# Cross-attention kernel: moving three small transposes in TensorE's order, and a copy on ScalarE with them

**Profiler page.** One profiled execution on the slowest core, in us unless ns is written; L12 is line 12 of the kernel. 1 busy time (PEld: TensorE's weight loads), 2 busy tenths in 40 slices (PEclk: granted clock), 3 DMA queues, 4 the chain that ended last, 5 costly groups with the idle time before them and its releaser, 6 DMA issues.

```text
span 244.7 us, 5757 instructions
## 1 busy us (share of the span) xinstructions
PE 220.2 (90%) x1802; PEld 192.6 (79%) x1802; DVE 172.4 (70%) x496; ACT 134.3 (55%) x456; POOL 56.6 (23%) x147
## 2 busy tenths in 40 slices
PE   2997694789999999999999999999999999999783
PEld 2975692569977997799779978898889887987682
DVE  2337887448795878587868877697859785878542
ACT  2384016175657474748473866387446845664760
POOL 6302307203320333031403060216012600210010
PEclk9999977599999999999999999999999999999999
DMA  7952038994004400251014200520062002000001
GB/s 174 285 176 67 5 120 224 198 198 148 3 1 125 131 25 0 74 154 52 1 55 159 60 0 31 184 60 0 27 188 60 0 27 80 0 0 29 27 3 54
DMA packets 11773, 19.60 MB, mean 80 GB/s; under 512 B 1438, under 2 KB 7934, under 8 KB 11758
## 3 DMA queue, kind: packets, MB, share of 16 engines
q1 hardware_dynamic: 11199, 18.27, 26.9%
q10 hardware_dynamic: 558, 1.14, 1.9%
HBM read 14.16 MB, written 2.62 MB: 69 GB/s over the span
## 4 chain that ended last, share of the span: by engine, by line
PE 65%; DVE 14%; ACT 12%; issue 4%; POOL 2%; DMA 1%; DVEq 0%; SPq 0%; POOLq 0%; ACTq 0%
PE bank_a L1064 11%; PE bank_d L1259 11%; ACT probs L639 9%; PE scores L1216 6%; PE turned L1059 5%; PE bank_d L1064 5%; PE bank_a L1146 4%; PE bank_d L1059 4%; PE scores L1188 3%; PE bank_d L1111 3%; PE bank_d L1312 2%; PE scores L1059 2%; DVE neg_max L825 2%; DVE k_last L812 2%; PE turned L1204 2%
## 5 line engine op out<-in xcount | busy, mean ns | idle before, releaser
L639 ACT ACTIVATE probs<-scores,neg_max 128x124 f32<-128x124 f32 x128 | 44.6, 375 | 10.2 <-DVE neg_max L825 10.2
L825 DVE TENSOR_REDUCE neg_max<-scores 128x4 f32<-128x512 f32 (+1 forms) x64 | 41.4, 677 | 6.2 <-PE scores L1216 4.0
L628 ACT ACTIVATE probsT<-turned 128x512 f32<-128x512 f32 x32 | 17.4, 594 | 28.8 <-PE turned L1204 28.8
L1259 PE MATMUL bank_d<-v_sb,probsT 124*128 124x40 f32 x256 | 30.6, 278 | 0.0
L1259 PEld LDWEIGHTS bank_d<-v_sb,probsT 124*128 124x128 f32 x256 | 30.4, 192 | 0.0
L1064 PE MATMUL bank_a<-xT_r,wq_r 128*120 128x256 f32 (+1 forms) x192 | 26.7, 288 | 1.6 <-DVE xT_r L764 1.6
L639 ACT ACTIVATION_READ_ACCUMULATOR probs<-scores,neg_max 128x1 f32 x128 | 27.9, 218 | 0.0
L1064 PEld LDWEIGHTS bank_a<-xT_r,wq_r 128*120 128x120 f32 (+1 forms) x192 | 23.5, 179 | 3.3 <-issue 3.1
L544 ACT ACTIVATE probsT<-turned 124x512 f32<-124x512 f32 x32 | 17.5, 597 | 12.9 <-PE turned L1059 12.9
L1216 PE MATMUL scores<-k_blocks,qT 120*128 120x372 f32 (+2 forms) x96 | 24.6, 394 | 0.0
L1312 PE MATMUL bank_d<-wout_r,hsT_r 128*128 128x320 f32 x128 | 22.9, 319 | 1.0 <-DVE hsT_r L923 1.0
(11 more groups left out here) (130 smaller groups left out, 417.0 us busy)
## 6 DMA issues: line engine op xcount, KB each, us to landing
xT<-in_x_cols SPq DMA_DIRECT2D x8, 384.0 KB, 4.1
x_h<-in_x_heads SPq DMA_DIRECT2D x8, 360.0 KB, 3.6
x_sb<-in_x SPq DMA_DIRECT2D x8, 320.0 KB, 3.2
vw_stack<-vw_part SPq DMA_DIRECT2D x16, 160.0 KB, 6.2
out<-out_sb SPq DMA_DIRECT2D x16, 160.0 KB, 1.8
ctxT<-in_ctx_cols SPq DMA_DIRECT2D x8, 256.0 KB, 4.1
wq<-in_Wq ACTq DMA_DIRECT2D x1, 528.0 KB, 10.4
wqT<-in_WqT ACTq DMA_DIRECT2D x1, 506.2 KB, 7.0
```

The costliest lines, as they stand in the source:

```text
L628: nc.scalar.activation(probsT[:, 4 * half:4 * half + 4, :], turned[half].rearrange("k (h q) -> k h q", h=4), ACT.Exp) \
L639: last = nc.scalar.activation(probs[:, h, 0:keys], scores[half][:, k * keys:(k + 1) * keys], ACT.Exp, bias=neg_max[:, h:h + 1], accum_out= ...
L825: v.tensor_reduce(neg_max[:, 4 * half:4 * half + 4], scores[half][:, 0:4 * keys].rearrange("q (h k) -> q h k", h=4), AX.X, ALU.max, negate ...
L1259: last = mm(dst[:, h * D:(h + 1) * D], probsT[0:keys, h, :], v_sb[0:keys, at.par, b, h * D:(h + 1) * D], start=True, stop=True)
```

**Old kernel.**

| what | value |
|---|---|
| median of three runs | 245.96 us (245.5 to 246.05) |
| the profiled execution's own time | 246.47 us |
| its span in the trace | 244.7 us |
| PE busy | 220.2 us (90%) |
| DVE busy | 172.4 us (70%) |
| ACT busy | 134.3 us (55%) |
| POOL busy | 56.6 us (23%) |
| chain that ended last, by engine | PE 65%, DVE 14%, ACT 12%, issue 4% |

**Reference program.**

```python
enc, ca = ctx[:, :124, :], ctx[:, 124:, :]
hs     = mha(x @ Wq, enc @ Wk, enc @ Wv)
ca_q1  = einsum('btc,th->bch', ca, Wq_ca)[:, indices, :]   # 192 channels picked down to 128
ca_hs1 = mha(ca_q1, x, x)
ca_hs2 = mha(ca_hs1 @ Wq, ca @ Wk_ca, ca @ Wv_ca)
out    = (hs + ca_hs2) @ Wout + b_out + x
```

**Change tried.** Three things are moved; no arithmetic changes.

1. In all pairs but the last, TensorE turns the second sequence's tiles (`turn_tiles(at, 1)`) behind the third unit's probabilities (`turn_probs(unit(at, 2))`) and no longer ahead of them.
2. The extra probabilities of a pair are turned (`turn_probs3`) within the last `weigh` of the pair before, right behind `turn_stack`, and no longer in the pair's own start. ScalarE copies them out (`copy_probs3`) ahead of `high_ctx` and of the turned exponentials, and no longer behind them.
3. In the last pair, TensorE weighs the second tiles ahead of the second projection and turns them in the middle of it (after the fourth of its eight matmul steps). ScalarE copies them ahead of the third unit's exponentials, and VectorE finishes the second output behind the second normalisation. The bank order of the last pair follows: PV1 comes before out1.

```diff
 def of_d(end, front):
-    return (end * ["hsT0"] + ["PV0"] + end * ["out0"] + front * ["KT2"] + end * ["out1"] + ["PV1"]
-            + front * ["KT01"] + front * ["MsT"] + ["PV2", "PV3"])
+    out1 = end * ["out1"]
+    return (end * ["hsT0"] + ["PV0"] + end * ["out0"]
+            + (["KT2"] + out1 + ["PV1", "KT01", "MsT"] if front else ["PV1"] + out1)
+            + ["PV2", "PV3"])
@@ ScalarE, body
                 if not first:
                     values_before(at, 0)
                     values_before(at, 1)
+                    copy_probs3(at)
                 if more:
                     high_ctx(at)
                 exps_turned(unit(at, 0))
                 if not first:
                     high_hidden(at, 0)
-                    copy_probs3(at)
                 copy_tiles(at, 0)
                 if not first:
                     high_hidden(at, 1)
                 exps_turned(unit(at, 1))
+                if not more:
+                    copy_tiles(at, 1)
                 exps(unit(at, 2), 0, KEYS)
-                copy_tiles(at, 1)
-                if more:
+                if more:
+                    copy_tiles(at, 1)
                     front(at, "QM")
@@ VectorE, body
                 maxima(unit(at, 2), KEYS)
-                if not first:
+                if more and not first:
                     finish(at, 1, 1 - at.par)
                 norm(at, 1)
+                if not more:
+                    finish(at, 1, 1 - at.par)
                 over_heads(at, 1)
@@ TensorE, weigh
                     if k == 3 and h == 2 and at.kind != "last":
                         turn_stack(at.next(), 0)
+                        turn_probs3(at.next())
@@ TensorE, add_hidden
                     if b == 0 and i == 2 and at != "epilogue":
                         turn_stack(at, 1)
+                    if b == 1 and i == 3 and at != "epilogue" and at.kind == "last":
+                        turn_tiles(at, 1)
@@ TensorE, body
                 if not first:
                     turn_hidden(at, 0)
-                    turn_probs3(at)
@@
                 token_scores(at, 0)
+                if not more:
+                    weigh_tiles(at, 1)
                 if not first:
                     project(at, 1)
-                weigh_tiles(at, 1)
-                if more:
+                if more:
+                    weigh_tiles(at, 1)
                     front(at, "QM")
-                turn_tiles(at, 1)
                 turn_probs(unit(at, 2), KEYS)
+                if more:
+                    turn_tiles(at, 1)
                 token_scores(at, 1)
```

More of the change, by code:

```diff
@@ L80, in next @@
     def next(self):
-        return At(self.j, self.a, self.b + 1, "next")
+        return At(self.j, self.a, self.b + 1, "mid")
 class Ring:
```

**Forecast.** TensorE's own order was taken to bound the kernel where the tile move acts, in every pair but the last. Sum: 245.96 - 3.2 + 1.4 - 0.4 = 243.8 us, range 242.4 to 245.4 us.

**After the run.** New time over old: 0.982, so faster.

The changed kernel took 241.31 us as the median of four runs (241.06 to 241.51), beside 245.73 us for the kernel before. The ratio is 0.982, with a 95% interval of 0.980 to 0.984.

What follows compares the result with a forecast made beforehand.

Steps and rivals of the forecast that it cites:

- the loss that it booked for the extra probabilities' transposes: Pair boundary: two more transposes before the turned scores make TensorE late, 7 x 0.2 = 1.4 us lost.
- the tile wait: TensorE's wait for ScalarE's tile copy; probability transposes put ahead fill it, saving 7 x 0.45 = 3.2 us.
- VectorE's second normalisation: All pairs but the last: it starts about 0.4 us later, yet nearly the whole tile wait is saved.
- level with TensorE again at the key blocks: VectorE, normalising later, meets TensorE again at the key blocks, so nearly the whole wait is saved.
- the feared case: VectorE takes back 0.45 us a pair, boundary costs 0.3 us, last pair gives nothing: near 247.5 us; slower: chance 0.06.
- The emptied place: TensorE's old place for the extra-probability transposes: emptying it returns nothing, as VectorE runs without a gap there.
- the exponentials 0.5 us later: Last pair: exponentials start about 0.5 us later behind the tile copy, but only half the transposes then follow.
- the second token scores 0.4 us earlier: Last pair: the 1.48 us wait goes; next token scores and the tail start about 0.4 us earlier.
- A rival: From the experiments: moving the extra probabilities fills idle time and empties a crowded place, gaining 1 to 2 us; no chance given.

**Why the forecast had the right direction and half the size.**

The main cause of the measured gain is the tile move in the seven pairs before the last. TensorE no longer stands for ScalarE's tile copy before it turns the third unit's probabilities. With this move alone the kernel went from 245.72 to 240.75 us. In the trace each steady pair became 0.69 us shorter (24.56 us from 25.24 us), and 7 x 0.69 = 4.8 us. The forecast had 3.2 us for it. Most of the rest of the miss is the loss that it booked for the extra probabilities' transposes, twice what they cost.

1. **The forecast took the tile wait to be worth 0.45 us a pair, 3.2 us in all. The cause was right, and this is the term that was mis-sized most: it was 0.69 us a pair.** The 0.48 us of the matmul row, from which the 0.45 us came, was idle time after the drawn end of the projection before it. A TensorE row is drawn past the moment at which the next independent operation may start: with the wait gone, the transposes started 1.03 us after a projection that is drawn 1.20 us long. The true cost of the wait stood in the weight-load row of the same instruction, 0.70 us, and summed over the kernel before it stood in the waits of the weight loads (us in total, times, longest):

```profile
PEld bank_d L1059 <- ACT by_tile L544: 7.8, 9, 1.7
```

   The matmul side of the same nine waits had 5.6 us. The Trainium skill, in "Perfetto Trace Analysis", section "Tensor Engine Instruction (MATMUL, LD_WEIGHTS)", says that the reported end of a TensorE instruction is estimated from its size and is not observed. This case's rows agree in that the drawn end is no bound for the next start: 1.03 us from start to next start beside 1.20 us drawn.

2. **The forecast had VectorE's second normalisation 0.4 us later and VectorE level with TensorE again at the key blocks. It was, and the delay was smaller.** The normalisation's reciprocal started 153.92 - 151.77 = 2.15 us after the QM projection in the kernel before, and 150.49 - 148.16 = 2.33 us after it in the changed kernel, 0.18 us later. VectorE's key blocks started 6.08 us after that projection before the change (157.85 - 151.77) and 5.37 us after it with the change (153.53 - 148.16), 0.71 us sooner. So VectorE took back nothing, and the feared case in which it would eat the gain did not come. That case was also summed wrongly: nothing gained and 0.3 us lost at each of seven boundaries would be 245.96 + 2.1 = 248.1 us, not 247.5 us.

3. **The forecast had the extra probabilities' move cost 0.2 us at each of seven pair boundaries, 1.4 us in all, and return nothing. The direction was right, and the size was about double the measured one, 0.10 to 0.13 us.** Alone it made the kernel 0.7 us slower (246.39 us against 245.72), and the steady period grew from 25.24 to 25.34 us; with that move taken out of the changed kernel, the period fell from 24.69 to 24.56 us. The traces of before and after show where half of the price went. The weighing's last ten operations started 0.07 us after the stack's turn before (166.29 to 166.36 us) and 0.31 us after it in the changed kernel (161.98 to 162.29 us), so the two transposes took 0.24 us. But from those ten operations to the turned scores it was 1.17 us before and 1.03 us after: 0.14 us of that stretch had been a wait for VectorE's placed maxima. It did not show as idle time, since the ten weighings are drawn to 166.36 + 1.26 = 167.62 us, past the start of the turned scores at 167.53 us. The forecast took TensorE and VectorE as level there and gave the two transposes their full price. The net is 0.10 us.

   The emptied place gave nothing back, as forecast. TensorE's transposes of the second hidden tile wait for VectorE's maxima (the changed kernel's row shows 0.29 us of it), and their weight loads started 1.41 us after the maxima's start in both traces (169.81 - 168.40 and 165.60 - 164.19). The gap before them grew from 0.37 to 0.56 us: nearly all of the removed transposes' 0.22 us became idle time.

4. **For the last pair the forecast had the exponentials 0.5 us later and the second token scores 0.4 us earlier. The shape was right, the sizes were 0.76 us and 0.18 us.** The tile weighing, put right behind the first token scores, stood 0.32 us before it started, and the tile copy and the exponentials wait behind it. Without that gap the exponentials would have come about 0.44 us later (an estimate, 0.76 - 0.32), near the forecast; that it cost the missing 0.2 us of the gain is argued and not tested.

The forecast terms were -3.2, +1.4 and -0.4 us. The traces show about -4.8 us (7 x 0.69), +0.8 us (seven times 0.10 to 0.13) and -0.2 us, which is -4.2 us and agrees with the 4.21 us from the first turned scores to the end in the traces. The 4.4 us of the medians differs from it by less than single runs of one kernel do (241.06 to 241.51 us). A rival was that the surplus over 2.2 us came from the extra probabilities, which would fill idle time; it falls, since that move alone is slower and the changed kernel without it is faster (240.44 us against 241.36).

**What to carry to other kernels.**

Price a TensorE wait that bounds the kernel from start to start, or by the weight-load row, and not by the idle time printed on the matmul row: here the latter hid 0.2 of 0.7 us, seven times over. A wait's length is no gain where something else is nearly as late: in the last pair a wait of 1.48 us went, and the exponentials left 0.18 us of it. Judge by the same measure whether two engines are level at a meeting point, for a wait shorter than the drawn tail does not show as idle at all. And before work is moved out of a crowded stretch, see who sets the stretch's pace: where VectorE did, taking two transposes off TensorE mainly lengthened its gap from 0.37 to 0.56 us, while they cost 0.10 us where TensorE was the one waited for.

**What the runs showed of the hardware.**

The weighing of tiles holds 32 columns of weights in the array, and the operations around it hold 112 or 128. In the changed kernel, from the second pair on, a gap of 0.17 to 0.32 us stands before each such block, and one of 0.20 us behind it where the next operation waits for nothing else. From the steady pair after the change:

```profile
172.28 0.38 PEld L1243 LDWEIGHTS bank_d<-probsT,xg 128*32 128x32 f32 x16 [0.19 <-issue]
172.28 0.64 PE L1243 MATMUL bank_d<-probsT,xg 128*32 128x128 f32 x16
...
172.85 0.98 PEld L1070 LDWEIGHTS bank_a<-xT_r,wq_r 128*112 128x112 f32 x8 [0.20 <-issue]
```

In the last pair the same weighing, put behind the token scores, stood 0.32 us, with the profile naming VectorE's output sum, which the weighing does not wait for in the kernel's code. The Trainium skill has a rule that fits, in "TensorEngine Tiling (Array Packing)", section "Key Properties": a change of tiling mode drains the engine. The trace agrees in that gaps stand on both sides of the block: 0.19 and 0.20 us here, 0.32 and 0.20 us in the last pair. No run here had the weighing without the narrow operands, so that this is the cause is argued and not shown.
